# Self-attention's first three passes in another order on VectorE, with w1 turned by transfers

**Profile.** One profiled execution on the slowest core, in us unless ns is written; L12 is line 12 of the kernel. 1 busy time (PEld: TensorE's weight loads), 2 busy tenths in 40 slices (PEclk: granted clock), 3 DMA queues, 4 the chain that ended last, 5 costly groups with the idle time before them and its releaser, 6 DMA issues. The chain is left out here.

```text
span 1466.4 us, 32043 instructions
## 1 busy us (share of the span) xinstructions
PE 1422.0 (97%) x13395; PEld 1133.5 (77%) x13404; DVE 1060.2 (72%) x2136; ACT 689.7 (47%) x947; POOL 534.3 (36%) x501
## 2 busy tenths in 40 slices
PE   8799999999999999999999999999999997999898
PEld 4689898988788888888888888888888886555443
DVE  4686677745367777767777667777777777677898
ACT  2434444434343433433334434334344334888996
POOL 0000000000244444434544444444444443753676
PEclk9999999999999999999999999999999999999999
DMA  6243433333412112111121121121211210438895
GB/s 215 97 140 103 133 102 105 107 112 115 139 37 78 43 51 77 43 48 66 50 76 45 44 70 51 45 76 50 70 37 49 78 55 25 120 125 321 278 346 197
DMA packets 85184, 147.34 MB, mean 100 GB/s; under 512 B 5298, under 2 KB 53042, under 8 KB 83250
## 3 DMA queue, kind: packets, MB, share of 16 engines
q1 hardware_dynamic: 85042, 145.31, 29.8%
HBM read 101.25 MB, written 44.04 MB: 99 GB/s over the span
## 5 line engine op out<-in xcount | busy, mean ns | idle before, releaser
L877 POOL TENSOR_TENSOR xa_psum<-xa_pr 125x448 f32<-125x448 f32 x126 | 152.8, 1213 | 299.9 <-DVE xa_pr L1100 299.9
L1100 DVE TENSOR_SCALAR xa_pr<-xa_pr,xa_keep 125x448 f32<-125x448 f32 x384 | 151.9, 452 | 131.3 <-ACT xa_pr L929 131.3
L929 ACT ACTIVATE xa_pr<-xa_bSC 125x1344 f32<-125x1344 f32 x128 | 165.5, 1293 | 120.9 <-PE xa_bSC L1224 117.6
L904 ACT ACTIVATE xa_kf<-xa_bKV,xa_bk 128x376 f32<-128x376 f32 x128 | 73.5, 575 | 191.9 <-PE xa_bKV L1143 191.8
L910 ACT COPY xa_v<-xa_bKV 125x512 f32<-125x512 f32 x96 | 56.2, 585 | 206.9 <-PE xa_bKV L1154 201.4
L1143 PE MATMUL xa_bKV<-left_xn,wA 128*128 128x376 f32 x768 | 149.8, 343 | 0.0
L880 POOL TENSOR_TENSOR xa_psum<-xa_psum,xa_pr 125x448 f32<-125x448 f32 x126 | 145.9, 1158 | 9.9
L1143 PE MATMUL xa_bKV<-xa_cx,wA 128*128 128x376 f32 x768 | 149.3, 343 | 0.0
L1154 PE MATMUL xa_bKV<-wZ,left_xn 128*125 128x512 f32 x576 | 142.0, 395 | 1.9 <-POOL xa_ones L846 1.9
L1154 PE MATMUL xa_bKV<-wZ,xa_cx 128*125 128x512 f32 x576 | 141.1, 393 | 0.0
L1143 PEld LDWEIGHTS xa_bKV<-left_xn,wA 128*128 128x128 f32 x768 | 130.0, 188 | 8.9 <-issue 5.3
(11 more groups left out here) (258 smaller groups left out, 2424.5 us busy)
## 6 DMA issues: line engine op xcount, KB each, us to landing
wraw<-in_ctxT SPq DMA_DIRECT2D x32, 752.0 KB, 4.9
ff_hr<-h_scratch SPq DMA_DIRECT2D x28, 512.0 KB, 6.5
wraw<-in_w SPq DMA_DIRECT2D x8, 1024.0 KB, 5.0
xa_qf<-q_scratch SPq DMA_DIRECT2D x32, 224.0 KB, 4.9
xa_x<-x_scratch SPq DMA_DIRECT2D x28, 256.0 KB, 4.8
x_scratch<-xa_x SPq DMA_DIRECT2D x28, 256.0 KB, 2.0
h_scratch<-ff_hq SPq DMA_DIRECT2D x8, 896.0 KB, 4.9
h_scratch<-ff_hs SPq DMA_DIRECT2D x8, 896.0 KB, 4.6
```

The source lines that it names most:

```text
L877: nc.gpsimd.tensor_tensor(psum01[:], third(h, 0), third(h, 1), ALU.add).then_inc(p01_ok, 1)
L929: nc.scalar.activation(pr[h][:], bSC[0:TW, :, 0:TC * S], ACT.Exp, scale=XSCALE).then_inc(exp_ok, 1)
L1100: nc.vector.tensor_scalar(third(h, t), third(h, t), EM50, bound, ALU.max, ALU.min).then_inc(pr_ok, 1)
```

**Timings so far.**

- time, median of 3 runs: 1469.66 us (1469.57 to 1470.28)
- the profiled execution's own time: 1468.2 us
- its span: 1466.4 us
- TensorE (PE) busy: 1422.0 us, 97% of the span
- VectorE (DVE) busy: 1060.2 us, 72%
- ScalarE (ACT) busy: 689.7 us, 47%
- granted TensorE clock, mean of the span: 0.991 of full speed
- 1 MB transfers into wraw from the inputs, issue to landing: 5.0 us median
- self-attention's passes on TensorE: from 29.55 us to about 374 us

**Computes.**

```python
def _L0_attn_ref(x, qkv, o_proj, gamma, beta):
    x_norm = (x - mu) / jnp.sqrt(var + EPS) * gamma + beta
    q, k, v = x_norm @ qkv[:, :KEY], x_norm @ qkv[:, KEY:2 * KEY], x_norm @ qkv[:, 2 * KEY:]
    scores = jnp.einsum('bsk,btk->bst', q, k) * scale
    attn = jax.nn.softmax(jnp.where(causal[None], scores, -jnp.inf), axis=-1)
    return (attn @ v) @ o_proj + residual

def _quant_per_channel(w):            # w1 (2048 x 512) and w2 (512 x 2048)
    scale = jnp.maximum(jnp.max(jnp.abs(w), axis=1) / QMAX, EPS)
    q = jnp.clip(jnp.round(w / scale[:, None]), -QMAX, QMAX)
...
    x = _layernorm(x + _L0_attn_ref(...))
```

**Modification.**

- Transfers: the first tokens are loaded between the second and the third chunk of wq and wk. Unit 1 goes to raw[0] instead of wraw. `turn(pair)` issues four transposing transfers of 128 x 512 bf16 each from wint into w1q, behind the load of the next unit; the identity transposes on TensorE, their copies on ScalarE and the bf16 identity go. VectorE waits for a pair's four transfers before it writes wint again.
- VectorE: statistics(1) and unit(1) before pass 0; mixed_low(0) and then unit(2) at the start of pass 1; split(2) before the third tile of results(0); mixed_low(1) and the split of wQ at the end of pass 1; unit(3) at the end of pass 2; from pass 3 on the order of before.
- TensorE: the scores take the last chunk of gT after the other three; the banks of the queries of pass 5 are swapped; the last pass's queries wait chunk by chunk; the last output tiles' and the unit's waits follow.

```diff
+        def unit_rows(g):
+            return raw[0] if g == 1 else wraw
+
+        def query_bank(g, c):
+            return bM[(c + (g == LAST - 2)) % 2]
...
+                if c == 1:
+                    sp.dma_start(xh[0], x_v[0]).then_inc(x0_in, 16)
...
-                sp.dma_start(wraw[:], src[g // 2]).then_inc(u_in, 16)
+                sp.dma_start(unit_rows(g)[:], src[g // 2]).then_inc(u_in[g % 2], 16)
 
             def rows(g):
                 sp.dma_start(own[g % 2][:, 0:tiles(g), :], x_t[:, tile0(g):tile0(g) + tiles(g), :]).then_inc(r_in[g % 2], 16)
 
+            def turn(pair):
+                for j in range(C):
+                    sp.dma_start(w1q[:, :, pair * D + j * P:pair * D + (j + 1) * P], wint[:, j * D:(j + 1) * D], transpose=True).then_inc(u_turn, 16)
+
+            def tokens_in(g):
+                sp.dma_start(xh[g % 2], x_v[g]).then_inc(x_in[g % 2], 16)
+
+            def result(g):
+                sp.dma_start(x1_t[:, tile0(g):tile0(g + 1), :], own[g % 2][:, 0:tiles(g), :]).then_inc(x1_out, 16)
+
+            def queries_out(g):
+                sp.wait_ge(q_ok, 4 * (g + 1))
+                sp.dma_start(q_v[:, batches(g)], q_s[g % 2]).then_inc(q_out, 16)
+
             unit(0)
             sp.wait_ge(prod_done, 4)
-            sp.dma_start(xh[1], x_v[1]).then_inc(x_in[1], 16)
+            tokens_in(1)
+            unit(1)
+            sp.wait_ge(u_int, 1)
+            unit(2)
+            turn(0)
+            sp.wait_ge(u_int, 2)
             rows(0)
-            sp.wait_ge(u_int, 1)
-            unit(1)
             sp.wait_ge(prod_done, 8)
             sp.dma_start(qraw[:], xwq).then_inc(w_in[C + 2], 16)
-            for g in range(NG):
+            sp.wait_ge(ut_done, 4)
+            tokens_in(2)
+            sp.wait_ge(u_int, 3)
+            unit(3)
+            turn(1)
+            sp.wait_ge(ut_done, 8)
+            tokens_in(3)
+            sp.wait_ge(x1_ok, tile0(1))
+            result(0)
+            sp.wait_ge(xw_lo, 1)
+            rows(1)
+            sp.wait_ge(tx1_done, 4)
+            sp.wait_ge(x1_out, 16)
+            rows(2)
+            sp.wait_ge(x1_ok, tile0(2))
+            result(1)
+            queries_out(0)
+            sp.wait_ge(u_int, 4)
+            unit(4)
+            sp.wait_ge(ut_done, 12)
+            tokens_in(4)
+            for g in range(3, NG):
                 if g + 2 < NG:
                     sp.wait_ge(u_int, g + 2)
                     unit(g + 2)
+                    if g % 2 == 1:
+                        turn(g // 2 + 1)
...
-            def unit(g, f):
-                if g % 2 == 0:
-                    act.wait_ge(u_turn, 2 * g + f + 1)
-                    nc.scalar.copy(w1q[:, f, g // 2 * D:(g // 2 + 1) * D], bW[:, 0:D]).then_inc(u_ok, 1)
...
             def body(g):
-                if g >= 1:
+                if g == 1:
+                    mixed_low(0)
+                if g >= 3:
                     mixed_low(g - 1)
+                    if g < LAST:
+                        unit(g + 1)
+                if g == 1:
+                    unit(2)
                 if 1 <= g < LAST:
-                    unit(g + 1)
-                if g < LAST:
                     statistics(g + 1)
-                else:
+                if g == LAST:
...
+                if g == 1:
+                    results(0, range(2))
+                    split(2)
+                    results(0, range(2, 3))
+                    x1_moments(0)
+                    mixed_low(1)
+                    x1_norm(0)
+                    weights(w_in[C + 2], qraw, wQ, 0)
+                    return
                 if g >= 1:
-                    results(g - 1)
+                    results(g - 1, range(tiles(g - 1)))
                     x1_moments(g - 1)
                 if g < LAST:
                     split(g + 1)
                 if g >= 1:
                     x1_norm(g - 1)
+                if g == 2:
+                    unit(3)
                 if g == 0:
                     product_low(7)
-                    weights(w_in[C + 2], qraw, wQ, 0)
-                    unit(1)
 
             statistics(0)
             normalise(0)
             for k in range(4):
                 product_low(k)
             split(0)
-            for k in range(4, 6):
-                product_low(k)
+            product_low(4)
+            statistics(1)
+            product_low(5)
             unit(0)
+            unit(1)
...
+                    if late is not None and k == 0:
+                        pe.wait_ge(x1hi_ok, late - 3 + c)
                     if late is not None and r == 1 and c == 0:
-                        pe.wait_ge(*late)
+                        pe.wait_ge(x1lo_ok, late)
...
-            def unit(g, f):
-                if g % 2 == 1:
-                    return
-                pe.wait_ge(u_int, g + 1)
-                if f == 0:
-                    wait(pe, pt_ok, g)
-                wait(pe, u_ok, 2 * g + f)
-                for j in range(C):
-                    mm = nc.tensor.transpose(bW[:, j * P:(j + 1) * P], wint[:, j * D + f * P:j * D + f * P + P], identb[:])
-                mm.then_inc(u_turn, 1)
...
-                pe.wait_ge(g_ok, 4 * g + 4)
                 wait(pe, sc_ok, g)
-                for j in range(GB):
-                    for c in range(C):
-                        mm = nc.tensor.matmul(bS[0:S, j * S:(j + 1) * S], gT[:, c, j * S:(j + 1) * S],
-                                              xnT[:, c, j * S:(j + 1) * S], start=c == 0, stop=c == C - 1)
+                for part in (range(C - 1), range(C - 1, C)):
+                    pe.wait_ge(g_ok, 4 * g + part[-1] + 1)
+                    for j in range(GB):
+                        for c in part:
+                            mm = nc.tensor.matmul(bS[0:S, j * S:(j + 1) * S], gT[:, c, j * S:(j + 1) * S],
+                                                  xnT[:, c, j * S:(j + 1) * S], start=j + c == 0, stop=j + c == GB + C - 2)
                 mm.then_inc(s_done, 1)
...
                     weight_product(6)
-                elif g == 1:
-                    output(0, range(0, 2))
                 else:
-                    output(g - 1, range(tiles(g - 1)))
-                unit(g, 3)
+                    output(g - 1, range(2 if g == 1 else tiles(g - 1)))
```

More of the change, by code:

```diff
@@ L113, in self_attention @@
         wint = n.sb("wint", [P, C * D], BF16)
-        identb = n.sb("identb", [P, P], BF16)
         wmax, wstep, winv = n.sb("wmax", [P, C]), n.sb("wstep", [P, C]), n.sb("winv", [P, C])
@@ L134, in self_attention @@
         bX = bT + bO
-        bW = bP[:].bitcast(BF16)
         bG = bM + [bS, bP] + bM + bM
-        flat = wraw[:].rearrange("p c d -> p (c d)")
         w_in, small_in = [n.sem(f"w_in{i}") for i in range(C + 3)], n.sem("small_in")
@@ L152, in self_attention @@
         agg_go = n.sem("agg_go")
-        u_in, u_step, u_round, u_int = n.sem("u_in"), n.sem("u_step"), n.sem("u_round"), n.sem("u_int")
-        u_turn, u_ok, xw_in, xw_hi, xw_lo = n.sem("u_turn"), n.sem("u_ok"), [n.sem(f"xw_in{i}") for i in range(2)], n.sem("xw_hi"), n.sem("xw_lo")
+        u_in, u_step, u_round, u_int = [n.sem(f"u_in{i}") for i in range(2)], n.sem("u_step"), n.sem("u_round"), n.sem("u_int")
+        u_turn, xw_in, xw_hi, xw_lo = n.sem("u_turn"), [n.sem(f"xw_in{i}") for i in range(2)], n.sem("xw_hi"), n.sem("xw_lo")
         ctx_in, chi_ok = n.sem("ctx_in"), n.sem("chi_ok")
@@ L185, in _ @@
                     sp.dma_start(raw[k][:, c, :], w[:, c, :]).then_inc(w_in[c], 16)
-            sp.dma_start(xh[0], x_v[0]).then_inc(x0_in, 16)
+                if c == 1:
+                    sp.dma_start(xh[0], x_v[0]).then_inc(x0_in, 16)
             for k, w in enumerate((wvT, wo)):
@@ L216, in _ @@
                     sp.dma_start(wraw[:, :, 0:TP], ctxT[0]).then_inc(ctx_in, 16)
[L217 to L223, removed]
-                if g >= 1:
[L225 to L229, removed]
+                sp.wait_ge(tx1_done, 4 * (g - 1))
+                sp.wait_ge(x1_out, 16 * (g - 1))
+                rows(g)
+                sp.wait_ge(x1_ok, tile0(g))
+                result(g - 1)
+                if g < LAST:
+                    queries_out(g - 2)
                 sp.wait_ge(ut_done, 4 * g + 4)
                 if g + 2 < NG:
-                    sp.dma_start(xh[g % 2], x_v[g + 2]).then_inc(x_in[g % 2], 16)
+                    tokens_in(g + 2)
                 if g == LAST:
                     sp.dma_start(raw[1][:], xw[1]).then_inc(xw_in[1], 16)
-            sp.wait_ge(q_ok, 4 * LAST)
-            sp.dma_start(q_v[:, batches(LAST - 1)], q_s[0]).then_inc(q_out, 16)
+            queries_out(LAST - 2)
+            sp.wait_ge(u_turn, 16 * C * C)
             sp.wait_ge(x1_ok, tile0(NG))
-            sp.dma_start(x1_t[:, tile0(LAST):tile0(NG), :], own[1][:, 0:tiles(LAST), :]).then_inc(x1_out, 16)
+            result(LAST)
+            queries_out(LAST - 1)
             for h in range(2):
@@ L246, in _ @@
```

(64 more changed lines are left out.)

**Estimate beforehand.** The prediction took TensorE, busy 97% of the span, to bound the kernel where the change acts. Gains of about 19.5 us, less what comes back in pass 3, left about 16 us: 1454 us, range 1449.5 to 1462.

**After the run.** Run time went down by 1.4%.

The changed kernel takes 1448.75 us (median of 4 runs, 1447.32 to 1449.48) against 1469.62 us before (4 runs): 20.9 us less, a ratio of 0.9861 with a 95% interval of 0.9849 to 0.9872.

A forecast was written before the change was run, and what follows sets the result against it.

The forecast's parts named there:

- the transposes: Self-attention, TensorE: 16 groups of w1's identity transposes leave, 3.5 us, plus 0.96 us of waiting for the copy in pass 0.
- 9.4 us: Pass 1: stop of 6.67 us and 2.7 us of slower product go when mixed_low(0) follows mixed(0) at once.
- the 4.1 us at pass 2: Pass 2's late start of 2.47 us and product of 11.58 instead of 9.97 go, as split(2) and mixed_low(1) move ahead.
- the split scores: Passes 0 and 1: splitting the last chunk of the scores saves about 0.5 us.
- the new tail: End of self-attention: the regrouped tail saves about 1 us.
- the strongest way to a slower kernel: First passes: a transposing transfer takes over 10 us, delaying queued tokens and weight rows; about 1475 us; slower by over 0.2%: 0.07.
- what comes back in pass 3: Unit(3) shares unit(4)'s buffer; VectorE reaches pass 3's scores some 2 us late, TensorE loses 1 to 4 us.
- The sum before it: Self-attention: all gains together, before subtracting what comes back in pass 3, about 19.5 us.
- the slow second half product of pass 1: Pass 1, product with wA: 5.11 + 7.58 us busy against 9.97 undisturbed; 2.7 us booked as gain.
- the slow product of pass 2: Pass 2, product with wA: 11.58 instead of 9.97 us, booked within the 4.1 us gained by moving split(2) and mixed_low(1).

**Why the prediction had the direction and the cause right, and the size too small.**

**The main cause was seen.** The largest part of the 20.9 us gained (1469.62 to 1448.75), about 9 us, comes from VectorE handing TensorE the low parts of the mixed values at 58 us instead of 70 us; of the rest, about 4 us were at pass 2 and 4 to 5 us in the transposes, as forecast. TensorE's product of pass 1 had stopped for 6.67 us in front of its third chunk: ScalarE may overwrite gT only when VectorE has made those low parts, and VectorE made them behind the split of wQ and the quantisation of weight unit 1. Putting just those two back between pass 0 and the low parts brought back a stop of 6.68 us, with matmuls at half clock behind it, and cost 9.0 us. The prediction had 9.4 us for this.

**Which of the two mattered more.** With only the split of wQ put back the kernel took 1450.18 us, 1.4 more than the changed one; with unit 1 as well, 1457.7. The split alone nearly fitted into the time of TensorE's first half product; unit 1 behind it did not. Unit 1 alone was not put back, and neither were the moves that took away the 4.1 us at pass 2, the split scores or the new tail: for those the traces show that the time is gone, and not which edit did it.

**The transposes.** The prediction took 3.5 us for 16 groups of identity transposes leaving TensorE and 0.96 us for a wait. With the transposes put back on TensorE alone the changed kernel took 1453.56 us, 4.8 more. With nothing but this part changed, the trace of the old kernel is 4.5 us ahead at the end of self-attention, but its median is only 1.9 us lower (ratio 0.9976 to 0.9995). Why its other runs are slower than the traced one stays open, and with it what the transfers are worth without the new order. What the prediction named as the strongest way to a slower kernel, transfers of over 10 us that hold up tokens, did not come: 128 KB land in 4.6 us (at most 6.9), the four of the first unit are issued between 37.3 and 42.6 us, and the tokens that might have queued behind them are issued at 55.2.

**The failed step: what comes back in pass 3.** The prediction subtracted about 3.5 us from its sum, since unit 3 at the end of pass 2 keeps the buffer from unit 4; VectorE would reach the scores "some 2 us late by my count, and TensorE would lose 1 to 4 us". TensorE lost 0.94 us, so this term was mis-sized: 3.5 us is more than even the lateness that it counted. VectorE was late by 1.53 us, and a part of that was no cost of the change: before, VectorE already took up these scores 0.59 us after they were done, at no loss; after, it was 1.53 us, and nearly the whole difference is the wait of 0.83 us for unit 4's transfer. Nor does lateness grow on its way to TensorE: with 2.28 us of extra work on VectorE ahead of these scores, it came 3.50 us late and TensorE lost 2.92. The loss in pass 3 is the lateness less 0.6 us. That step made 2.6 us (3.5 - 0.94) of the 5.2 by which the forecast was short; with it right, the forecast would have been about 1451.4 us.

**The sum before it was a little small as well.** The forecast had 19.5 us of gains. The trace has 20.2 us net, so 21.2 us with the 0.94 added back: 0.45 us of the excess are at the start, for which the prediction had nothing; pass 1 gained 1.1 us beside its stops and its clock, where 0.5 was booked for the split scores; the tail gained 1.4 instead of 1; the rest is small. What remains of the 5.2 us, about 1.0, is rounding and the difference between the medians (20.9 us) and what one trace shows (20.2 us up to the end of self-attention).

**A right number with an untold cause.** The prediction booked the slow second half product of pass 1 (7.58 us) and the slow product of pass 2 (11.58 us) with VectorE's order, and did not say why their matmuls took longer. They were matmuls at a lower clock: 0.50 granted (1.2 GHz) for 4 us after the stop of 6.67 us, and 0.50 again from 99.2 to 101.2 us, shortly after the stop of 2.47 us. That it booked them at full size without this reason was luck in part. Removing the stops returned the clock too (1.00 over the whole stage), so the sum held: 2.7 and 1.6 us, together a fifth of the gain, are clock and not waiting. Reading it would have mattered for the placing of unit 3: with it back before the scores of pass 2 the kernel took 6.1 us more, from a stop of 4.6 us and 2.3 us of slow clock behind it, less the 0.9 us that pass 3 gave back.

**What to carry to other kernels.**

When one engine bounds a stage and another feeds it in order, list for each hand-over how late the feeder comes and how much room the bound engine has; optional work, such as quantising weights, goes where the feeder waits anyway, and in pass 3 here it cost nothing until a room of 0.6 us was used up, and one for one after that. A stop of TensorE can cost more than itself, since matmuls after it may run at half clock (2.7 us behind the stop of 6.67 us): a busy time well above that of the same group in an undisturbed pass, with the granted clock beside it, tells this from a hidden wait. For work put on the transfer queue, check the issue time on the queue's engine and what stands behind it in the list, not only the bytes.

**What the hardware showed that was not expected.**

- The granted clock was 0.50 for 4 us after stops of 6.67 and 4.60 us. After one of 2.47 us it was still 1.00 for 1 us and only then 0.50 (99.2 to 101.2 us). It stayed at 1.00 after stops of 0.82, 1.22 and, with the added reduction, 2.80 us.
- After the stop of 1.88 us at the start of cross-attention, the first 12 matmuls took 3.06 us in the traces of the kernels before and after, and 4.6 us in five of the experiments. Over the first 3.6 us the clock reads 1.00 in the traces of before and after and 0.53 to 0.65 in those five, so the same idle time does not always have the same effect. The Trainium skill, "TensorE: Matmul & The Clock Gate", Part 1, says that how many matmuls of one kernel run slow at its start varies from run to run. No run here shows that: each trace is of another kernel, and they show only that kernels alike at this place can differ.
- A transposing transfer of 128 KB between two buffers on the chip held SyncE for 1.28 us, about four times as long as most plain ones (0.33 us), and brought many small packets: those under 512 B rose from 5298 to 14002 with 16 such transfers, 544 for each.
